# Fewer Strassen pairs in a dense layer, with the sums and preparations dealt out anew

### What does this kernel compute?

```python
x = L0_attn_data                                   # (4, 1024, 1024) float32
x = layernorm(x + einsum('bsk,nk->bsn', x, weight * block_mask))
x = layernorm(x + x @ W1.T + bias + lora(x))       # adapters chosen per batch element
...
```

### Which lines change?

The pairs are tiles 7 to 26 (ten pairs), so two more tiles at either end are computed plainly. VectorE does all four groups of weight sums, two ahead of the fourth tile's split and two between later splits; GpSimd does the input sums of all pairs. The preparations stand behind a pair's last addition and the operands of the next. The weights of the second block are built beside five tiles, with loads three parts further ahead. The core of the diff:

```diff
-S_BEG, S_END = 5, 29
+S_BEG, S_END = 7, 27
...
-TAIL_PARTS = {S_END: range(0, 6), S_END + 1: range(6, 11), S_END + 2: range(11, PARTS)}
+TAIL_PARTS = {S_END: range(0, 3), S_END + 1: range(3, 7), S_END + 2: range(7, 10), S_END + 3: range(10, 13),
+              S_END + 4: range(13, PARTS)}
...
# SyncE
                 if s > S_END:
-                    for n in TAIL_PARTS[s]:
+                    for n in range(TAIL_PARTS[s].start + 3, min(TAIL_PARTS[s].stop + 3, PARTS)):
                         load_w(n)
...
# VectorE
-            for g in range(2, GROUPS):
-                t_sums(dve, summed, g, KC + 1 + SUMS * (g - 2))
+            t_sums(0)
+            t_sums(1)
             split_x(FIRST)
-            half_stats(0, 0)
-            half_stats(0, 1)
-            aggregate(0)
+            for s in range(2):
+                half_stats(s, 0)
+                half_stats(s, 1)
+                aggregate(s)
+            t_sums(2)
             split_x(FIRST + 1)
...
+            t_sums(3)
...
                 if more:
                     op_lo(p + 1, A12)
-                    x_sums_of(dve, p + 1)
                     op_lo(p + 1, S2)
                     op_lo(p + 1, S3)
...
                 if more:
                     op_lo(p + 1, S1)
-                extra(a)
-                extra(a + 1)
                 join(p, 2)
                 joined_stats(p, 2)
                 aggregate(a)
                 if more:
                     op_lo(p + 1, S4)
+                extra(a - 2)
+                extra(a - 1)
...
# GpSimd
-            for g in range(2):
-                t_sums(pool, x_summed, g, SUMS * g)
-            root(0)
-            root(1)
-            x_sums_of(pool, 0)
-            for s in range(2, S_BEG - 1):
+            for s in range(S_BEG - 2):
                 root(s)
+            add_x(0)
+            root(S_BEG - 2)
             for p in range(PAIRS):
                 a = S_BEG + 2 * p
                 root(a - 1)
+                if p + 1 < PAIRS:
+                    add_x(p + 1)
                 root(a)
```

More of the change, by code:

```diff
@@ L120, in x_sums @@
 def x_sums(p, i):
-    return 2 * SUMS + SUMS * p + i + 1
+    return SUMS * p + i + 1
 def t_count(m):
@@ L535, in op_wall @@
             return [wall[:, i, half * HALF:(half + 1) * HALF] for i in range(2)]
[L537 to L563, removed]
         def flat(ap):
@@ L1211, in _ @@
                     paired_product(p, j)
-                    if p == pair_of(8) and j == S1:
+                    if p == 1 and j == A12:
                         first_biases()
@@ L1395, in t_hi @@
             def t_hi(m):
[L1397 to L1401, removed]
+                act.wait_ge(summed, KC + 1 + 2 * m + 2)
+                if m >= 4:
                     act.wait_ge(w0_lo_ready, t_count(m - 2))
@@ L1575, in _, with extra @@
                 w0_hi(k)
-            def extra(s):
-                if s == 6:
+            def extra(p):
+                if p == 1:
                     act.wait_ge(win_ready, 1)
                     act.activation(flat(win_hi[:]), flat(win_in[:]), ACT.Identity).then_inc(win_hi_ready, 1)
-                if s == 12:
+                if p == 3:
+                    lora_hi(0)
+                if p == 4:
                     act.wait_ge(radius_ready, 1)
                     act.activation(rho[:], radius[:], ACT.Tanh).then_inc(rho_ready, 1)
-                if s == 13:
-                    lora_hi(0)
-                if s == 18:
+                if p == 6:
                     lora_hi(1)
@@ L1596, in _ @@
             normalise(0)
+            t_hi(2)
+            t_hi(3)
+            normalise(1)
             evacuate(2, 0)
-            t_hi(2)
-            normalise(1)
             evacuate(2, 1)
-            t_hi(3)
-            normalise(2)
             evacuate(3, 0)
             t_hi(4)
+            split_x(FIRST + 2)
+            normalise(2)
+            evacuate(3, 1)
+            t_hi(5)
+            evacuate(4, 0)
+            t_hi(6)
+            normalise(3)
+            evacuate(4, 1)
+            t_hi(7)
+            split_x(FIRST + 3)
+            normalise(4)
+            evacuate(5, 0)
             for j in range(A11, S1):
                 op_hi(0, j)
[L1607 to L1613, removed]
+            evacuate(5, 1)
+            normalise(5)
+            evacuate(6, 0)
+            evacuate(6, 1)
             for j in range(S1, PRODUCTS):
@@ L1618, in _ @@
                 if p > 0:
+                    normalise(a - 2)
                     op_hi(p, A22)
@@ L1638, in _ @@
                     take_b(0, 1)
-                extra(a)
-                extra(a + 1)
+                extra(p)
                 if more:
                     op_hi(p + 1, S4)
-                normalise(a)
+            normalise(S_END - 2)
             take_a(0)
@@ L1652, in _ @@
                         normalise(s - 1)
-                    if i == 3:
-                        evacuate(s, 0)
+                evacuate(s, 0)
                 if s == S_END + 1:
@@ L1826, in op_lo, with t_sums @@
                 dve.tensor_tensor(lo, op_source(p, j), hi.bitcast(F32), ALU.subtract).then_inc(lo_ready, 1)
+            def t_sums(g):
+                first = KC + 1 + SUMS * g
+                b11, b12 = [w0_in[:, g, cols] for cols in (FIRST_HALF, LAST_HALF)]
+                b21, b22 = [w0_in[:, g + GROUPS, cols] for cols in (FIRST_HALF, LAST_HALF)]
+                dve.wait_ge(w0_lo_ready, g + GROUPS + 2)
+                dve.tensor_tensor(b11, b12, b11, ALU.subtract).then_inc(summed, 1)
+                dve.tensor_tensor(b12, b22, b12, ALU.subtract).then_inc(summed, 1)
+                dve.wait_ge(summed, first + 2)
+                dve.tensor_tensor(b22, b22, b11, ALU.subtract).then_inc(summed, 1)
+                dve.wait_ge(summed, first + 3)
+                dve.tensor_tensor(b21, b21, b22, ALU.subtract).then_inc(summed, 1)
             def t_low(m):
@@ L2312, in extra @@
                     lora_low(1)
-            for g in range(2, GROUPS):
-                t_sums(dve, summed, g, KC + 1 + SUMS * (g - 2))
+            t_sums(0)
+            t_sums(1)
             split_x(FIRST)
-            half_stats(0, 0)
-            half_stats(0, 1)
-            aggregate(0)
+            for s in range(2):
[3 more added lines that the diff above has]
+            t_sums(2)
             split_x(FIRST + 1)
-            half_stats(1, 0)
-            half_stats(1, 1)
-            aggregate(1)
             t_low(0)
             t_low(1)
+            t_sums(3)
+            t_low(2)
+            t_low(3)
             half_stats(2, 0)
-            t_low(2)
             half_stats(2, 1)
             aggregate(2)
-            t_low(3)
             half_stats(3, 0)
             t_low(4)
-            for j in range(A11, S1):
-                op_lo(0, j)
+            split_x(FIRST + 2)
             half_stats(3, 1)
@@ L2339, in _ @@
             t_low(6)
-            t_low(7)
             half_stats(4, 1)
             aggregate(4)
+            t_low(7)
+            split_x(FIRST + 3)
+            half_stats(5, 0)
+            for j in range(A11, S1):
+                op_lo(0, j)
+            half_stats(5, 1)
+            aggregate(5)
+            half_stats(6, 0)
+            half_stats(6, 1)
+            aggregate(6)
             for j in range(S1, PRODUCTS):
@@ L2385, in _ @@
                         weight_lo(n - 1)
-                    if i == 3:
-                        half_stats(s, 0)
+                half_stats(s, 0)
                 if s == S_END + 1:
@@ L2646, in _, with add_x @@
                 mask(k)
-            for g in range(2):
-                t_sums(pool, x_summed, g, SUMS * g)
-            root(0)
-            root(1)
-            x_sums_of(pool, 0)
-            for s in range(2, S_BEG - 1):
+            def add_x(p):
+                xa, xb = pair_in(p)
+                for s in range(S_BEG + 2 * p, S_BEG + 2 * p + 2):
+                    pool.wait_ge(x_loaded[s % 2], 16 * x_loads(s))
+                if p > 0:
+                    pool.wait_ge(lo_ready, op_count(p - 1, S1))
+                pool.tensor_tensor(x_sum[:, 0], xb[:, FIRST_HALF], xb[:, LAST_HALF], ALU.add).then_inc(x_summed, 1)
+                pool.wait_ge(x_summed, x_sums(p, 0))
+                pool.tensor_tensor(x_sum[:, 1], x_sum[:, 0], xa[:, FIRST_HALF], ALU.subtract).then_inc(x_summed, 1)
+                pool.tensor_tensor(x_sum[:, 2], xa[:, FIRST_HALF], xb[:, FIRST_HALF], ALU.subtract).then_inc(x_summed, 1)
+                if p > 0:
+                    pool.wait_ge(lo_ready, op_count(p - 1, S4))
+                pool.wait_ge(x_summed, x_sums(p, 1))
+                pool.tensor_tensor(x_sum[:, 3], xa[:, LAST_HALF], x_sum[:, 1], ALU.subtract).then_inc(x_summed, 1)
+            for s in range(S_BEG - 2):
                 root(s)
+            add_x(0)
+            root(S_BEG - 2)
             for p in range(PAIRS):
@@ L2658, in _ @@
                 root(a - 1)
+                if p + 1 < PAIRS:
```

(3 more changed lines are left out.)

### What did one profiled run look like?

One profiled execution on the slowest core, in us unless ns is written; L12 is line 12 of the kernel. 1 busy time (PEld: TensorE's weight loads), 2 busy tenths in 40 slices (PEclk: granted clock), 3 DMA queues, 4 the chain that ended last, 5 costly groups with the idle time before them and its releaser, 6 DMA issues.

```text
span 1704.3 us, 23156 instructions
## 1 busy us (share of the span) xinstructions
PE 1647.9 (97%) x7966; PEld 1327.5 (78%) x7966; DVE 1151.2 (68%) x2164; ACT 672.3 (39%) x995; POOL 451.0 (26%) x391
## 2 busy tenths in 40 slices
PE   9889999989999999999989999999999999999998
PEld 7677777868888888888876766666778788888886
DVE  7777777655555555556777877777868776776633
ACT  3544444443333333322344555545433333433311
POOL 5501001120000000000266777773222222222200
PEclk9899999999999999999999999999899999999999
DMA  7223323343233333332050000001456456555421
GB/s 273 87 87 124 112 99 112 128 168 122 101 115 117 113 111 110 116 139 89 35 185 26 1 1 1 1 0 69 160 193 215 156 204 216 181 190 186 136 87 50
DMA packets 73125, 196.61 MB, mean 115 GB/s; under 512 B 8882, under 2 KB 17074, under 8 KB 72754
## 3 DMA queue, kind: packets, MB, share of 16 engines
q1 hardware_dynamic: 52274, 125.92, 22.1%
q10 hardware_dynamic: 20736, 69.22, 10.3%
HBM read 122.75 MB, written 72.35 MB: 114 GB/s over the span
## 4 chain that ended last, share of the span: by engine, by line
PE 79%; DVE 8%; issue 5%; ACT 4%; POOL 2%; DMA 1%; ACTq 0%; POOLq 0%; DVEq 0%; SPq 0%
PE ps L881 13%; PE ps L883 13%; PE ps L882 13%; PE ps L1129 6%; PE ps L1071 3%; PE ps L962 3%; PE ps L895 3%; PE ps L963 3%; PE ps L964 3%; PE ps L1077 2%; PE ps L1029 2%; PE ps L1121 2%; PE ps L1119 2%; PE ps L1120 2%; PE ps L1097 1%
## 5 line engine op out<-in xcount | busy, mean ns | idle before, releaser
L2559 POOL TENSOR_TENSOR rstd<-var_eps,minus_half 128x1 f32<-128x1 f32 x96 | 66.3, 691 | 843.5 <-DVE minus_mean L1856 843.5
L881 PE MATMUL ps<-wall_x,x_hi 128*128 128x512 f32 x624 | 251.7, 403 | 11.1 <-issue 7.1
L883 PE MATMUL ps<-wall_x,x_lo 128*128 128x512 f32 x624 | 246.1, 394 | 0.0
L882 PE MATMUL ps<-wall_x,x_hi 128*128 128x512 f32 x624 | 246.0, 394 | 0.0
L881 PE MATMUL ps<-wall_y,x_hi 128*128 128x512 f32 x512 | 202.4, 395 | 0.0
L883 PE MATMUL ps<-wall_y,x_lo 128*128 128x512 f32 x512 | 199.6, 390 | 0.0
L882 PE MATMUL ps<-wall_y,x_hi 128*128 128x512 f32 x512 | 199.4, 389 | 0.0
L1816 DVE TENSOR_TENSOR row<-ps,bias 128x512 f32<-128x512 f32 x128 | 87.9, 687 | 105.7 <-PE ps L883 104.3
L881 PEld LDWEIGHTS ps<-wall_x,x_hi 128*128 128x128 f32 x624 | 119.0, 191 | 38.4 <-issue 9.3
L883 PEld LDWEIGHTS ps<-wall_x,x_lo 128*128 128x128 f32 x624 | 118.8, 190 | 25.8
L882 PEld LDWEIGHTS ps<-wall_x,x_hi 128*128 128x128 f32 x624 | 119.3, 191 | 23.2
(11 more groups left out here) (334 smaller groups left out, 3638.9 us busy)
## 6 DMA issues: line engine op xcount, KB each, us to landing
x_scratch<-row ACTq DMA_DIRECT2D x64, 512.0 KB, 2.7
x_in<-x_scratch SPq DMA_DIRECT2D x64, 512.0 KB, 3.9
out<-row ACTq DMA_DIRECT2D x32, 512.0 KB, 2.7
x_in<-in_x_t SPq DMA_DIRECT2D x29, 512.0 KB, 3.2
w_first<-in_w_t SPq DMA_DIRECT2D x56, 256.0 KB, 3.0
cx<-x_scratch SPq DMA_DIRECT2D x24, 512.0 KB, 4.2
x_scratch<-cx ACTq DMA_DIRECT2D x24, 512.0 KB, 3.4
w_more<-in_w_t SPq DMA_DIRECT2D x40, 256.0 KB, 2.9
```

Source lines behind the costliest of these rows:

```text
L881: pe.matmul(bank, hi[:, k], wall[:, k, 0, cols], start=(k == 0), stop=False)
L882: pe.matmul(bank, hi[:, k], wall[:, k, 1, cols], start=False, stop=False)
L883: return pe.matmul(bank, lo[:, k], wall[:, k, 0, cols], start=False, stop=(k == KC - 1))
L2559: pool.tensor_tensor(rstd[:, i:i + 1], var_eps[:, i:i + 1], minus_half[:, 0:1], ALU.pow)\
```

### How fast was the old version?

| | us |
|---|---|
| median of 3 runs | 1699.33 (1698.82 to 1704.85) |
| the profiled execution's own time | 1706.03 |
| its span | 1704.3 |
| TensorE busy | 1647.9 (97%) |
| VectorE busy | 1151.2 (68%) |
| ScalarE busy | 672.3 (39%) |
| GpSimd busy | 451.0 (26%) |

### Faster or slower?

The kernel now needs 1.8% less time.

The changed kernel takes 1670.47 us (median of 4 runs, 1668.96 to 1670.96) against 1699.34 us: 28.9 us less, a ratio of 0.9821 (95% interval 0.98 to 0.9843). The forecast was 1681 us, 1671 to 1693.

What follows compares the result with a forecast made beforehand. The prediction took TensorE to bound the kernel through its gaps, lost clock and number of products. Its terms, 5.4 - 8.5 - 7 - 6 - 4, made about -20 us, hence 1681 us, with 1671 to 1693 us eight times in ten.

Steps and rivals of the forecast that it cites:

- the term for these pairs: In the pairs, TensorE waited 10.6 us for held products behind VectorE's preparations; moving these was counted at only -6 us.
- The bound: TensorE, busy for 97% of the span, bounds the kernel; only its gaps, clock lost after them and matrix products count.
- The cost of fewer pairs: Four tiles leave the pairs, adding 24 products of 0.22 us each on TensorE: +5.4 us.
- The weight sums: Ahead of the fourth tile, VectorE's sums without GpSimd beside them end earlier: 6.1 us gap goes, plus 2 to 3 us clock.
- The next weights: Building them over five tiles, loads three parts ahead, saves most of 4.7 and 3.9 us idle and some clock: -7 us.
- The start of the pairs: Where the pairs begin, a smoother start and its clock were to save 4 us.
- The way to a slower time: Late GpSimd input sums stop TensorE 1.5 us in each of ten pairs, tail gaps stay: about 1708 us; slower 0.07.

### Why was the prediction right in direction and too small?

The forecast was 18 us faster, to 1681 us with 1671 to 1693 as its range; its terms add up to 20.1 us. The kernel became 28.9 us faster, 1670.47 us, half a microsecond below the range. The main cause of the gain is that VectorE's preparations for later blocks no longer stand ahead of a pair's third addition (a pair is two tiles taken as one block product, and its additions join results that ScalarE holds to later ones): moved alone in the kernel before they took it from 1700.86 to 1683.30 us, and put back alone in the changed kernel they took that from 1670.47 to 1690.60 us. The step that failed is the term for these pairs: it was put at 6 us, and the trace shows 17.0.

- **The bound was right.** TensorE's gaps, its clock and its number of products set the time. It is still busy for 98% of the span after.
- **The cost of fewer pairs was right.** It was put at +5.4 us for 24 more products. An undisturbed pair takes 19.04 us, two plain tiles 21.77: 2.7 us for each of two pairs.
- **The weight sums were right by the trace.** With VectorE doing them alone, 6.1 us of gap ahead of the fourth tile and 2 to 3 us of clock were to go. The trace shows 6.2 us less up to the fourth tile and 3.0 us less in the two tiles behind it. With half of the sums back on GpSimd the gap of 6.1 us was back. The medians then differed by 4.4 us only, with overlapping intervals.
- **The next weights were about right by the trace.** Building the second block's weights beside five tiles was put at 7 us. The last five tiles take 6.0 us less although one pair became two plain tiles (+2.7), so 8.7 us of gaps and clock went. TensorE's wait for weight sums there fell from 5.1 to 0.7 us. No run moved this part alone, so its share of the median is not shown.
- **The start of the pairs was about right by the trace.** It was put at 4 us with its clock. The first pair took 3.7 us more than an undisturbed one before, and its two tiles, now plain, lose nothing. No run moved this part alone either.
- **The pairs failed.** The prediction named the right mechanism, held products late behind the preparations. But it counted only 6 us there. By the trace it was 17.0 us: the ten pairs of tiles 7 to 26 took 18.8 us more than ten undisturbed ones before, and 1.8 us more after. The run with the preparations moved alone agrees, with 17.6 us for twelve pairs. Two things made the term too small.
  - Lost clock and slow restarts were not counted for these pairs. Their waits come to 10.6 us and their loss to 18.8. The three pairs with waits of 2.2 to 2.8 us show a granted clock of 0.93 and lost another 1.8 to 2.2 us each; in them 23 products follow each other at about 0.43 us instead of 0.23, some 4.6 us together. The rest lies around the stops, most of it in pairs whose clock is 1.00.
  - Something was held back for the input sums on GpSimd, as if they would slow VectorE enough to stop TensorE again. They do slow it, but the pairs have the room: the waits fell by 10.0 us. With the sums back on VectorE the kernel took 1666.06 us and its second block began 2.5 us earlier, so their price was a few microseconds at most.
- **The way to a slower time did not come.** Input sums too late for TensorE in every pair were to cost 1.5 us each. In ten pairs the trace after shows two waits for held products, 0.6 us together.

The trace figures are those of one execution of each kernel, and that of before was 6.7 us above its median. By the medians, 28.9 us less the 17.6 of the preparations leaves 11.3 us for all other parts together if the parts simply add up, against 14.1 by the forecast's other terms. So the miss lies in the pairs by this account too.

### What carries over to other kernels?

Follow a short wait of the bounding engine back through every engine's program order. Here work that nobody waited for stood ahead of one addition on VectorE, and reached TensorE by way of statistics, a root, a normalisation and a held product; moved behind that addition, it cost almost nothing. Price such a wait with what the engine loses behind it, most of it clock, here 1.8 to 2.2 us on top of 1.8 to 2.8 us. Ask of each part of a combined change what it does alone: the move of the input sums to GpSimd made here no gain.

### What did the runs show of the hardware?

TensorE's clock: in the kernel before, the pairs whose longest wait was 1.03 us or less show a granted clock of 1.00, those with a wait of 1.82 to 2.83 us 0.92 or 0.93. In the pair with the wait of 2.83 us, eight products behind that wait follow each other every 0.43 us instead of every 0.23: the lower level of 1.2 GHz against 2.4 GHz.

VectorE and GpSimd: while GpSimd adds two SBUF tensors, one such addition of VectorE takes 1.67 to 1.78 us instead of 0.69, and GpSimd's own 1.60 to 1.74 instead of 1.29. In the changed kernel the input sums of the first pair do the same to a split of VectorE that takes 0.68 us elsewhere (timelines of GpSimd and of VectorE):

```profile
82.56 1.29 POOL L2651 TENSOR_TENSOR x_sum<-x_in 128x512 f32<-128x512 f32 x1 [4.36 <-DMA x_in<-in_x_t]
...
85.51 1.74 POOL L2654 TENSOR_TENSOR x_sum<-x_in,x_in 128x512 f32<-128x512 f32 x1
```

```profile
86.24 1.55 DVE L1803 TENSOR_TENSOR sum_lo<-x_sum,sum_hi 128x512 fp32r<-128x512 f32 x1
...
96.21 0.68 DVE L1803 TENSOR_TENSOR sum_lo<-x_sum,sum_hi 128x512 fp32r<-128x512 f32 x1
```

The Trainium skill, page "SBUF — State Buffer", section "SBUF: two separate sides", says that the two engines hold a shared pair of ports in turn, as an exclusive lock, when a VectorE operation has two SBUF inputs and GpSimd reads SBUF. The traces agree that each holds the other up, though an addition of each side by side took about 1.7 us, less than the 1.98 us (0.69 and 1.29) of one after the other.
